# Mask by ScalarE's sign function, and gathered rows transposed by DMA, in a graph-layer and expert kernel

**Trace summary.** The page is one execution under the profiler, slowest core; times in us unless marked ns, Lnnn a source line. Parts: engine busy times, 40 slices in busy tenths (PEclk is TensorE's granted clock), DMA queues, the critical chain, the costliest instruction groups (busy, mean ns, idle before and its releaser), DMA issues.

```text
span 1008.0 us, 23376 instructions
## 1 busy us (share of the span) xinstructions
PE 914.4 (91%) x7205; PEld 820.3 (81%) x7206; DVE 670.1 (66%) x1214; ACT 613.7 (61%) x1057; POOL 532.2 (53%) x461
## 2 busy tenths in 40 slices
PE   0689999999999999999996259999999999999994
PEld 0579999899999999999996148888898898898883
DVE  6967888888988888888888934344344444444431
ACT  5677777776777767777655125554554565565450
POOL 3444576555665656756545023555555555465553
PEclk9889999999999999999998559999999999999997
DMA  6745756557665566565435737333233233233322
GB/s 218 289 174 195 280 203 255 186 211 270 222 241 203 197 261 252 221 220 189 165 111 200 269 140 264 74 49 53 42 53 53 42 49 52 48 47 53 49 37 31
DMA packets 56522, 155.44 MB, mean 154 GB/s; under 512 B 9696, under 2 KB 43808, under 8 KB 48160
## 3 DMA queue, kind: packets, MB, share of 16 engines
q1 hardware_dynamic: 32944, 127.28, 34.1%
q0 software_dynamic: 13824, 19.18, 12.1%
q10 hardware_dynamic: 9712, 8.44, 2.5%
HBM read 119.88 MB, written 35.00 MB: 154 GB/s over the span
## 4 chain that ended last, share of the span: by engine, by line
PE 86%; DVE 7%; issue 2%; ACT 2%; DMA 2%; POOL 0%; SPq 0%; POOLq 0%; DVEq 0%; ACTq 0%
PE acc_ps L1264 22%; PE h_ps L505 19%; PE y_ps L520 18%; PE acc_ps L1269 12%; PE tr_ps L1249 11%; PE xt_ps L490 2%; PE lg_ps L1293 1%; DMA adj_tiles<-in_adj_dram 1%; DVE lane_hot L413 1%; DVE adj_tiles L1064 1%; PE ep_ps L1284 1%; ACT mask L859 1%; DVE half_val L410 1%; DVE half_hot L406 1%; PE ep_ps L1300 1%
## 5 line engine op out<-in xcount | busy, mean ns | idle before, releaser
L1264 PE MATMUL acc_ps<-cur,inc_hi 128*128 128x512 f32 x1024 | 371.5, 400 | 2.6 <-DVE inc_lo L1079 2.6
L1269 PE MATMUL acc_ps<-cur,inc_lo 128*128 128x256 f32 x1024 | 292.0, 290 | 5.3 <-DVE inc_lo L1079 5.3
L551 ACT ACTIVATE h_f<-h_ps,b_scaled,relu_scale 128x256 f32<-128x256 f32 x288 | 142.3, 558 | 184.5 <-PE h_ps L505 184.5
L1264 PEld LDWEIGHTS acc_ps<-cur,inc_hi 128*128 128x128 f32 x1024 | 194.5, 190 | 40.9 <-DVE inc_lo L1079 3.0
L1064 DVE SCALAR_TENSOR_TENSOR adj_tiles<-mask,rinv,adj_tiles 128x1024 f32<-128x1024 bf16 x128 | 204.5, 1598 | 0.0
L1269 PEld LDWEIGHTS acc_ps<-cur,inc_lo 128*128 128x128 f32 x1024 | 195.6, 191 | 7.1 <-DVE inc_lo L1079 5.8
L1079 DVE TENSOR_TENSOR inc_lo<-tr_ps,inc_hi 128x1024 fp32r<-128x1024 f32 x128 | 156.0, 1219 | 65.5 <-ACT inc_hi L870 65.3
L505 PE MATMUL h_ps<-x_t,w_resident 128*128 128x256 f16 x1728 | 196.7, 274 | 1.9 <-DVE x_t L589 1.0
L520 PE MATMUL y_ps<-w_resident,h_hl 128*128 x1728 | 194.4, 273 | 0.0
L603 DVE TENSOR_TENSOR h_hl<-h_f,h_hl 128x1024 f16<-128x1024 f32 x72 | 88.2, 1225 | 156.8 <-ACT h_hl L558 156.8
L505 PEld LDWEIGHTS h_ps<-x_t,w_resident 128*128 x1728 | 170.0, 98 | 23.0 <-issue 2.3
(11 more groups left out here) (137 smaller groups left out, 693.4 us busy)
## 6 DMA issues: line engine op xcount, KB each, us to landing
adj_tiles<-in_adj_dram SPq DMA_DIRECT2D x32, 2048.0 KB, 7.7
w_in<-in_L_ffn_w_dram SPq DMA_DIRECT2D x16, 1024.0 KB, 8.0
split_weights<-w_parts SPq DMA_DIRECT2D x16, 1024.0 KB, 5.9
w_resident<-split_weights SPq DMA_DIRECT2D x8, 2048.0 KB, 9.0
x_in<-in_x_dram SPq DMA_DIRECT2D x8, 512.0 KB, 5.3
x_res<-in_x_dram SPq DMA_DIRECT2D x32, 128.0 KB, 7.5
out_dram<-x ACTq DMA_DIRECT2D x32, 128.0 KB, 1.7
expert_inputs<-xhl ACTq DMA_DIRECT2D x32, 128.0 KB, 1.8
```

The lines of the kernel that those rows point to most:

```text
L551: nc.scalar.activation(h_f[:, f, :], h_ps[:, f, :], ACT.Relu, bias=b1s[:, bass.ds(e, 1), f], scale=ch[:, bass.ds(e, 1)]).then_inc(relu_rea ...
L1264: return nc.tensor.matmul(acc, inc_hi[:, g % 2, j * P:(j + 1) * P], cur[:, jc, :, :].rearrange("p h d -> p (h d)"), start=(jc == 0), stop= ...
L1269: return nc.tensor.matmul(acc[:, 0:D], inc_lo[:, g % 2, j * P:(j + 1) * P], cur[:, jc, 0, :], start=False, stop=False)
```

**Old kernel.**

| what | value |
|---|---|
| time, median of 3 (lowest, highest) | 1009.74 us (1007.8, 1011.22) |
| the profiled execution: time, span | 1009.86 us, 1008.0 us |
| busy over the span: TensorE, VectorE, ScalarE, GpSimd | 914.4, 670.1, 613.7, 532.2 us |
| from 0 to 55 us: TensorE busy | 18.87 us |
| from 55 to 300 us (first layer): TensorE, VectorE, ScalarE, GpSimd busy | 242.55, 209.29, 179.73, 141.16 us |
| from 700 to 960 us (experts): TensorE, VectorE, ScalarE, GpSimd busy | 260.00, 108.83, 141.09, 143.96 us |
| granted TensorE clock, and share of the DMA engines' time, from 700 to 960 us | 1.00, 0.31 |

**Task.**

```python
mask = adj > 0
head = mask.astype(float32)
head = head / maximum(sqrt(sum(head * head, axis=-1)), 1e-12)
inc = adj + head
x = x + (inc @ layernorm(x)) / sum(inc, axis=-1)

flat = layernorm(x)
gates = softmax(flat @ router_w + router_b)          # the best 2 of 8, renormalised: comb
hidden = relu(einsum('td,edf->etf', flat, w1) + b1[:, None, :])
eout = einsum('etf,efd->etd', hidden, w2) + b2[:, None, :]
out = x + einsum('te,etd->td', comb, eout)
```

**Modification.** The mask becomes ScalarE's Sign of 2^60 * adj - 2^-90, which is 1 or -1, written straight from the matrix as an 8-bit unsigned number (-1 becomes 0) and summed in the same instruction; a constant fifth term of 4096 and a factor of 0.5 turn the sum of signs into the count. GpSimd and VectorE write no masks. In the experts TensorE's 8 transposes, their PSUM tile, VectorE's copy and the fp16 identity go. ScalarE issues two DMA transposes for each tile (128 rows x 512 fp16 values, 128 KB each), from `x_g` to an `x_t` that now has two buffers, for tile s+1 between the first and the second half of its relu work on tile s.

```diff
-        mask = sb("mask", [P, 2, N], BF16, st2)
+        mask = sb("mask", [P, 2, N], U8, st2)
-        x_t = sb("x_t", [P, 2, DC, TT], F16)
+        x_t = sb("x_t", [P, 2, 2 * DC, TT], F16)
...
         def pe_experts(pe):
-            def turn(s, u):
-                wait(pe, gathered[u], (s // 2 + 1) * 32 if is_static(s) else (s - u) * 16 + 32)
-                wait(pe, x_t_ready, s)
-                for hl in range(2):
-                    for c in range(DC):
-                        for half in range(2):
-                            m = nc.tensor.transpose(xt_ps[:, hl, c, half * P:(half + 1) * P],
-                                                    x_g[:, u, half, :].bitcast(F16)[:, hl * D + c * P:hl * D + (c + 1) * P], ident16[:])
-                m.then_inc(x_turned, 1)
...
-                pe.wait_ge(x_t_ready, s + 1)
+                pe.wait_ge(x_t_ready[u], both_halves(s, u))
...
-                with has(s):
-                    turn(s, u)
...
         def act_experts(act):
+            def turn(s, u):
+                act.wait_ge(gathered[u], both_halves(s, u))
+                act.sem_inc(act_waited, 1)
+                for half in range(2):
+                    act.dma_start_transpose(x_t[:, u, :, half * P:(half + 1) * P],
+                                            x_g[:, u, half, :].bitcast(F16)[:, 0:2 * D]).then_inc(x_t_ready[u], 16)
+
+            turn(0, 0)
...
-            def hidden(s, u):
+            def hidden(s, u, part):
-                for f in range(FC):
+                for f in range(part * FC // 2, (part + 1) * FC // 2):
...
                 with has(s):
-                    hidden(s, u)
+                    hidden(s, u, 0)
+                if not is_static(s) or s + 1 < EXPERT_TILES:
+                    with has(s + 1):
+                        turn(s + 1, 1 - u)
+                with has(s):
+                    hidden(s, u, 1)
...
         # VectorE
-                    dve.wait_ge(x_turned, s + 1)
-                    nc.vector.tensor_copy(flat4(x_t[:]), flat4(xt_ps[:])).then_inc(x_t_ready, 1)
...
         # GpSimd
-                wait_apart(pool, x_turned, s - 1)
+                wait_apart(pool, x_t_ready[u], both_halves(s, u) - 32)
...
-                nc.gpsimd.tensor_scalar(mask[:, u % 2, g * GW:(g + 1) * GW], adj_t[:, u % 4, g * GW:(g + 1) * GW],
-                                        LEAST, 0.0, ALU.min, ALU.max).then_inc(mask_ready_pool, 1)
...
         # ScalarE
-                nc.scalar.activation(m, m, ACT.Copy, scale=1.0 / LEAST, accum_out=cnt4[:, u % 2, g:g + 1]).then_inc(count_ready, 1)
+                nc.scalar.activation(mask[:, u % 2, cols], adj_t[:, u % 4, cols], ACT.Sign, bias=mask_bias[:, 0:1], scale=MASK_SCALE,
+                                     accum_out=cnt4[:, u % 2, g:g + 1]).then_inc(count_ready, 1)
```

More of the change, by code:

```diff
@@ L12 @@
 BF16 = mybir.dt.bfloat16
+U8 = mybir.dt.uint8
 I32 = mybir.dt.int32
@@ L23 @@
 X_SCALE = 256.0
-LEAST = 2.0 ** -126
+MASK_SCALE = 2.0 ** 60
+MASK_BIAS = -(2.0 ** -90)
 def is_static(v):
@@ L80, in gnn_moe_kernel @@
         ident = sb("ident", [P, P], F32)
-        ident16 = sb("ident16", [P, P], F16)
         w_norm = sb("w_norm", [P, 2, E], F32)
@@ L126, in gnn_moe_kernel @@
         eps_head = sb("eps_head", [P, 1], F32, st2)
+        mask_bias = sb("mask_bias", [P, 1], F32, st2)
         rw = sb("rw", [P, DC, E], F32, st2)
@@ L131, in gnn_moe_kernel @@
         b1_sum = sb("b1_sum", [P, E], F32, st2)
-        cnt4 = sb("cnt4", [P, 2, GROUPS], F32, st2)
+        cnt4 = sb("cnt4", [P, 2, GROUPS + 1], F32, st2)
         cnt = sb("cnt", [P, 2], F32, st2)
@@ L161, in gnn_moe_kernel @@
         constants_set = sem("constants_set")
-        pool_waited = sem("pool_waited")
+        pool_waited, act_waited = sem("pool_waited"), sem("act_waited")
         ln_moments, ln_sdev, ln_scale, ln_scale_r, ln_chain = (
@@ L166, in gnn_moe_kernel @@
             sem("cur_f_ready"), sem("cur_f_ready_dve"), sem("cur_hi_ready"), sem("cur_ready"))
-        mask_ready, count_ready, inc_ready = sem("mask_ready"), sem("count_ready"), sem("inc_ready")
+        count_ready, inc_ready = sem("count_ready"), sem("inc_ready")
         cnt_ready, root_ready, rinv_ready = sem("cnt_ready"), sem("root_ready"), sem("rinv_ready")
-        mask_ready_pool = sem("mask_ready_pool")
         transposed, hi_ready, lo_ready, multiplied = sem("transposed"), sem("hi_ready"), sem("lo_ready"), sem("multiplied")
@@ L253, in gnn_moe_kernel @@
         y = sb("y", [P, 2, 2, D], F32)
-        xt_ps = ps("xt_ps", [P, 2, DC, TT], F16)
         h_ps = ps("h_ps", [P, FC, TT], F32)
@@ L271, in gnn_moe_kernel @@
         gathered = [sem("gathered0"), sem("gathered1")]
-        x_turned, x_t_ready, gate_copied = sem("x_turned"), sem("x_t_ready"), sem("gate_copied")
+        x_t_ready, gate_copied = [sem("x_t_ready0"), sem("x_t_ready1")], sem("gate_copied")
         product1, relu_ready, h_hi_ready, h_lo_ready = sem("product1"), sem("relu_ready"), sem("h_hi_ready"), sem("h_lo_ready")
@@ L478, in tile_e, with both_halves @@
             return eng.value_load(tile_expert[0:1, bass.ds(s, 1)], min_val=0, max_val=E - 1)
+        def both_halves(s, u):
+            return (s // 2 + 1) * 32 if is_static(s) else (s - u) * 16 + 32
         def pe_experts(pe):
             pe.wait_ge(routed, 1)
-            def turn(s, u):
-                wait(pe, gathered[u], (s // 2 + 1) * 32 if is_static(s) else (s - u) * 16 + 32)
-                wait(pe, x_t_ready, s)
-                for hl in range(2):
-                    for c in range(DC):
-                        for half in range(2):
-                            m = nc.tensor.transpose(xt_ps[:, hl, c, half * P:(half + 1) * P],
-                                                    x_g[:, u, half, :].bitcast(F16)[:, hl * D + c * P:hl * D + (c + 1) * P], ident16[:])
-                m.then_inc(x_turned, 1)
             def first_product(s, u):
@@ L506, in first_product @@
                                                           ].rearrange("p o f -> p (o f)"),
-                                                 x_t[:, xh, c, :], start=(n == 0), stop=(n == 3 * DC - 1))
+                                                 x_t[:, u, xh * DC + c, :], start=(n == 0), stop=(n == 3 * DC - 1))
                             n += 1
@@ L584, in take_rows @@
             def take_rows(s, u, has):
-                with has(s):
-                    dve.wait_ge(x_turned, s + 1)
-                    flat4 = lambda a: a.rearrange("p h c t -> p (h c t)")
-                    nc.vector.tensor_copy(flat4(x_t[:]), flat4(xt_ps[:])).then_inc(x_t_ready, 1)
                 if not is_static(s) or s >= 2:
@@ L594, in take_rows @@
                     e = tile_e(dve, s)
+                    dve.wait_ge(gathered[u], both_halves(s, u))
                     wait(dve, y_ready, s - 1)
@@ L668, in gnn_moe_kernel @@
         block = ctx.enter_context(nc.Block())
[L671 to L675, removed]
         def tiles_looped(eng, step, first, last):
@@ L760, in numbers @@
                                ).then_inc(constants_set, 1)
-            pool.wait_ge(ident_set, 2)
-            nc.gpsimd.tensor_copy(ident16[:], ident[:]).then_inc(constants_set, 1)
             numbers(lanes[:], [[1, P]], 0, 0)
@@ L772, in _ @@
             nc.gpsimd.memset(ones_row[:], 1.0).then_inc(constants_set, 1)
-            pool.wait_ge(constants_set, 10)
+            pool.wait_ge(constants_set, 9)
             nc.gpsimd.affine_select(out=earlier[:], in_=ones_b[:], compare_op=ALU.is_gt, fill=0.0, base=0,
@@ L812, in step @@
                 epilogue(t, u)
[L813 to L817, removed]
+                if not is_static(t) or t >= 1:
+                    low(t - 1, u - 1)
                 if u == 2:
@@ L821, in step @@
                     split_weights(i - 1, 1)
-            for g in range(GROUPS):
-                mask_of(2, 2, g)
             tiles_looped(pool, step, 1, 1)
@@ L836, in _ @@
             act.dma_start(rb[:], router_b.rearrange("(o e) -> o e", o=1).broadcast_to([P, E])).then_inc(consts_loaded, 16)
-            act.wait_ge(eps_set, 3)
+            act.wait_ge(eps_set, 5)
             def ln_root(c):
@@ L856, in count @@
             def count(t, u, g):
-                wait_mask(act, t, g)
-                m = mask[:, u % 2, g * GW:(g + 1) * GW]
-                nc.scalar.activation(m, m, ACT.Copy, scale=1.0 / LEAST, accum_out=cnt4[:, u % 2, g:g + 1]).then_inc(count_ready, 1)
+                if g == 0:
+                    act.wait_ge(adj_loaded[u % 4], (t // 4 + 1) * 16 if is_static(t) else (t - u % 4) * 4 + 16)
+                if not is_static(t) or t >= 2:
+                    act.wait_ge(inc_ready, (t - 2) * GROUPS + g + 1)
+                cols = slice(g * GW, (g + 1) * GW)
+                nc.scalar.activation(mask[:, u % 2, cols], adj_t[:, u % 4, cols], ACT.Sign, bias=mask_bias[:, 0:1], scale=MASK_SCALE,
```

(14 more changed lines are left out.)

**Estimate beforehand.** The prediction took TensorE to set the time in the experts, with the DMA transposes hidden. From 1009.7 us it took 16 us for the transposes and 3 us at the start, giving 991 us, range 984 to 1065.

**Effect.** New time over old: 0.9926, so faster.

The changed kernel takes 1002.9 us (median of 5 runs, 1001.4 to 1003.13), the kernel before 1010.3 us in the same comparison (5 runs). The ratio is 0.9926 with a 95% interval of 0.991 to 0.9942: 7.4 us faster, where 19 us had been forecast. The time lies inside the forecast range of 984 to 1065 us, but the change is less than half of the one forecast. The profiled executions have spans of 1000.0 us and 1008.0 us.

The account below looks back on a forecast made before the run.

Parts of the forecast that it names:

- 16 us from TensorE's transposes: Experts: removing TensorE's transposes from 36 tiles at 0.45 us each was to save 16 us.
- 3 us at the start: First layer's start: 5.24 us of VectorE's masks go from ahead of ScalarE's counts; 3 us of it counted as gain.
- the DMA transposes stay hidden behind other work: Experts: issue and landing of each tile's two DMA transposes were to fit in 5.45 us, adding no time.
- the transposes add 0.45 us a tile: Experts: TensorE is busy without a gap; a tile takes 10.93 us, its two products 5.24 us each, transposes the other 0.45.
- 5.45 us for issue and landing of both transposes: Experts: from the end of ScalarE's first relu half, 5.03 us after a product's start, to the next, 10.48 us after it.
- Even two in a row, 3.6 us, would fit: Experts: two plain 128 KB transfers of 1.8 us each fit in 5.45 us; no DMA transpose's price was known.
- The strongest way to the other side: Experts: small pieces make issue and landing 7.8 us, period 12.8, adding 68 us, about 1075 us; slower: three chances in eight.
- The work taken off GpSimd gives about nothing in the first layer: First layer: TensorE is busy 242.55 of 245 us, so relieving GpSimd gains about nothing.

**Why the prediction was wrong.**

A gain of 19 us was forecast and 7.4 us were measured (1002.9 against 1010.3 us). The direction was right and both gains came nearly in full: 16 us from TensorE's transposes and 3 us at the start were forecast, 14.9 and 3.3 us were measured between the same events of the two traces. What failed is the step that the DMA transposes stay hidden behind other work, which was worked out for one tile and taken for all 36. It put the cost of the new path at nothing; at the first two tiles it was 10.4 us.

- **TensorE sets the time in the experts, and the transposes add 0.45 us a tile.** Right. The period fell from 10.93 to 10.48 us, as forecast. It holds from tile 2 on.
- **There are 5.45 us for issue and landing of both transposes.** Right for a steady tile. The pair takes 4.6 us (2.60 us of issue, the second landing 3.3 us after its own issue begins). The issue begins at 785.04 us, 0.9 us before the end of the relu half behind which it stands in the program, and the tile's product starts at 791.37 us, so 1.7 us are to spare.
- **"Even two in a row, 3.6 us, would fit", from the plain 128 KB transfer's 1.8 us.** Low: a DMA transpose of the same size lands in 3.3 us. The Trainium skill states in "Advanced Engine Details and Errata", section "X-Bar Transpose (TRN2)", that on trn2 transposing DMAs are as fast as regular ones; here the landing took 1.8 times as long as that of a plain transfer of the same size, though that one went to DRAM, and the measurement decides. In a steady tile that cost no time.
- **The step that failed: the bound was worked out from one tile at 785 us and used for all 36.** At the entry to the experts three things differ. Tile 0 has nothing to hide behind: from the gathered rows to the product it took 2.5 us longer than by TensorE and VectorE. Tile 1 has no second product ahead of it: even with the weight loads out of the way TensorE waited 2.1 us for it, against 0.93 us and the transposes' 0.45 us before. And 8 MB of expert weights are being loaded, 2 MB at a time.
- **The main cause: contention for the DMA engines at the entry to the experts.** In the changed kernel TensorE stood idle for 6.97 us ahead of tile 1's first product while the rest of that tile's transposes passed beside 8 KB weight packets, and the next product took 7.47 us in place of 5.43 at a granted clock of 0.72. With the weight loads merely held until those transposes had landed, tile 1's product came 4.9 us earlier; but the time stayed at 1004.65 us, since tile 4's transposes met the loads and TensorE waited 7.30 us. With only tile 1's transposes issued early, a transpose of tile 3 took 11.92 us, and the time was 1002.89 us. With the loads paced between the transposes and tile 1's transposes early, the kernel took 995.61 us, ratio 0.9859: twice the gain of 7.4 us. The last two kernels differ only in the pacing, which is thus worth 7 us, and their intervals do not meet. With the loads paced and tile 1's transposes left late the kernel took 1000.67 us, so the late issue at tile 1 is the second cause. Part of the doubled gain is not the edits': in the two profiled executions 5.4 us lie in the experts and 1.7 us in the first layer, which is the same in both kernels.
- **The strongest way to the other side.** Transposes that are cut small, each issue holding ScalarE's queue some 3 us and the pair taking 7.8 us, were named as a price of every tile. The pieces are small (544 packets for 128 KB), but an issue held the queue for 1.3 us, and a pair took 7.8 us or more only beside the weight loads, at one tile in an execution. The mechanism had been seen and its condition had not.
- **The work taken off GpSimd gives about nothing in the first layer, and the masks at its start 3 us.** Right, within the noise. With the mask's part alone the kernel took 1007.51 us against 1009.92. From the first continuous work of TensorE to its end the first layer takes the same (497.9 us before, 497.6 after, taken from 60.00 and 57.00 us), though GpSimd's busy time in it fell from 284 to 135 us.

What stays open: the best of these kernels is 14.8 us faster, 4.2 us short of the 19. Its trace shows 2.0 us of gap and 1.9 us of a slower product at tile 4, and 2.4 us more than before at tile 0, against a first layer that ended earlier than forecast. How much could be had by keeping the gathers apart from the weights too was not tried. Nor is it known why one and the same first layer ends up to 2.7 us apart in these kernels.

**What to carry to other kernels.**

A transfer put in place of an engine's work lengthens the path from data to use, so a bound read from a steady tile must be read again at the first tiles, where the pipeline is not full, and wherever bulk loads run. Here a path of about 1.8 us on TensorE and VectorE became one of 4.6 us for a pair of DMA transposes, and of 8.5 to 13 us beside 2 MB loads. When an edit at such a place leaves the time as it was, look for the same gap some tiles later before giving up the theory: pace the bulk load instead of moving it.

**What the runs showed of the hardware.**

- A DMA transpose of 128x512 fp16 from SBUF to SBUF, issued by ScalarE, held the queue for 1.3 us, landed in 3.3 us (2.4 to 3.5 us in the steady stretch) and was 544 packets. All transposes together took 12.8% of the DMA engines from 700 to 960 us.
- Beside 2 MB loads in 8 KB packets, transposes of this size landed in 8.8 to 11.9 us at the tile that was hit hardest, and gathers in up to 8.3 us. In the changed kernel 40 packets of a transpose or fewer passed per microsecond beside 45 to 54 weight packets. In the landing of 11.92 us, with tile 1's transposes issued early, 156 packets of the transpose passed from 625 to 629 us beside 166 weight packets, near one for one; its first packet had passed 4 us after its issue, and the other 388 passed in the 4 us in which the loads ran out. So slow passing explains a part of the landing and a late first packet another; what held the first packet back is not shown.
- ScalarE's queue began to issue a DMA 0.9 us before the end of the activation that stands ahead of it in the program (785.04 against 785.93 us).
- An 8-bit mask written by ScalarE from the fp32 matrix took 1.14 us for 128x1024 where the bf16 pass took 1.05 us, and VectorE's pass that reads the mask fell from 1.61 to 1.40 us a group in the first layer once GpSimd wrote no masks and the mask had 8 bits. Which of the two did it was not separated; neither moved the time, as TensorE set it.
